# Sending expert outputs to their tokens' places tile by tile, in place of storing them sorted and gathering

## The edit

GpSimd no longer gathers. When a sparse tile's result lies in y_sb, GpSimd sends its 128 rows by one indirect transfer straight to the places of their tokens in a new DRAM array, y_home; SyncE's stores of y_sb go. When a group is done, SyncE loads each sequence's rows with one plain transfer into y_back. The places are found for each group by VectorE (`where`, `mark_lanes`, `mark_homes`, `owners`) and TensorE (`own_places`): marks of lane and tile are multiplied and summed, and rows that no token owns go to spare places. TensorE's second transposition of a sequence (`xt2`) waits for `owners`, since both use the bank r_ps. The transposing load takes two sorted tiles at a time (buffers: 3 of two tiles for 5 of one). In the tail sparse tiles get every second slot, and the subtraction hid_lo of all sparse tiles there is VectorE's, of the others GpSimd's.

```diff
-XT, HR, HB, YR = 5, 5, 8, 6
+XT, HR, HB, YR = 3, 5, 8, 6
...
-        other = not ready or (a - TAIL) % 3 == 0
+        other = not ready or (a - TAIL) % 2 == 0
...
+def back_slot(g, row):
+    return Y_SLOT[LAST_RANK[g]] + 6 + row
 def combine_slot(g, row):
+    a = back_slot(g, 0) + 4 + 3 * row
+    return max(a, TAIL + 16 + row) if a >= TAIL else a
...
+LO_DVE = [i for i in HI_ACT if TILES[i][0] == SPARSE]
...
-            def store_y(r):
...
-                wait_read(sync, i)
-                sync.dma_start(y_sorted[g % 2][tile * P:(tile + 1) * P, :], y_sb[r % YR][:, :]).then_inc(y_stored[r % YR], 16)
+            def load_back(g, row):
+                if row == 0:
+                    for i in range(YR):
+                        sync.wait_ge(y_stored[i], 16 * len(range(i, LAST_RANK[g] + 1, YR)))
+                if g:
+                    sync.wait_ge(combined, combined_rows(g - 1, row))
+                first = 1 + token_tile(g, ROUTE_GROUPS[g][row], 0) * 2 * P
+                sync.dma_start(y_back[:, row * 2 * TT:(row + 1) * 2 * TT, :],
+                               y_home[g][first:first + 2 * TT * P, :].rearrange("(k p) n -> p k n", p=P)).then_inc(gathered[row], 16)
...
             def xt2(j):
                 pe.wait_ge(pack_ready, j + 1)
+                if owned_before(j + 1):
+                    pe.wait_ge(owners_ready, owned_before(j + 1))
...
+            def own_places(g, b):
+                pe.wait_ge(lanes_ready, 2 * g + 2)
+                pe.wait_ge(home_ready, g + 1)
+                pe.wait_ge(v_ready, min(b + 2, ROWS))
+                pe.wait_ge(x1_done, b)
+                pairs = [(q, c) for q in range(token_tile(g, ROUTE_GROUPS[g][0], 0), MAXN) for c in range(2)]
+                for q, c in pairs:
+                    mm = pe.matmul(r_ps[:, 0:GTILES[g]], in_lane[:, q, c, :], home_in[:, q, c, 0:GTILES[g]],
+                                   start=((q, c) == pairs[0]), stop=((q, c) == pairs[-1]))
+                mm.then_inc(own_done, 1)
...
+            def mark_lanes(g, c):
...
+                dve.tensor_tensor(in_lane[:, t0:MAXN, c, :], lane_no[:, :].unsqueeze(1).broadcast_to([P, n, P]),
+                                  lane_of[:, t0:MAXN, c].unsqueeze(2).broadcast_to([P, n, P]), ALU.is_equal).then_inc(lanes_ready, 1)
...
-            def gather(g, row, t, c):
...
-                pool.indirect_dma_start(out=y_back[:, back_rows(g, row) + 2 * t + c, :], out_offset=None, in_=y_sorted[g % 2],
-                                        in_offset=bass.IndirectOffsetOnAxis(ap=place[g][c][:, tile:tile + 1], axis=0)).then_inc(gathers_of(g, row), 16)
+            def send_home(r):
+                i = ROUTED_TILES[r]
+                _, g, tile, _ = TILES[i]
+                if tile == 0:
+                    pool.wait_ge(owners_ready, g + 1)
+                wait_read(pool, i)
+                pool.indirect_dma_start(out=y_home[g], out_offset=bass.IndirectOffsetOnAxis(ap=owner[g][:, tile:tile + 1], axis=0),
+                                        in_=y_sb[r % YR][:, :], in_offset=None).then_inc(y_stored[r % YR], 16)
```

More of the change, by code:

```diff
@@ L74 @@
 S_PREFIX, S_DISPATCH, S_SCATTER = 23, 24, 27
+S_WHERE, S_LANES, S_VALUES, S_OWN, S_OWNERS = 1, (2, 4), 5, 14, 15
+E_WHERE, E_LANES, E_VALUES, E_OWN, E_OWNERS = 0, (1, 2), 4, 7, 8
 E_COPYO, E_OUT, E_RES, E_POW2, E_APPLY2, E_XHI, E_XLO = 1, 3, 3, 4, 5, 7, 8
@@ L175 @@
 BATCHES = batches()
+LOADS = [range(RANK[TILES.index((SPARSE, g, k, None))], RANK[TILES.index((SPARSE, g, min(k + 1, GTILES[g] - 1), None))] + 1)
+         for g in range(len(ROUTE_GROUPS)) for k in range(0, GTILES[g], 2)]
+LOAD_OF = {r: n for n, ranks in enumerate(LOADS) for r in ranks}
 def row_slots():
     out = []
-    for r, i in enumerate(ROUTED_TILES):
-        g = TILES[i][1]
+    for n, ranks in enumerate(LOADS):
+        g = TILES[ROUTED_TILES[ranks[0]]][1]
         a = scatter_slot(g, SCATTERS[g]) + 1
-        if r >= XT:
-            a = max(a, GU_SLOT[ROUTED_TILES[r - XT]] + 1)
+        if n >= XT:
+            a = max(a, GU_SLOT[ROUTED_TILES[LOADS[n - XT][-1]]] + 1)
         out.append(max(a, out[-1]) if out else a)
@@ L192 @@
 LAST_RANK = [RANK[LAST_TILE[SPARSE, g]] for g in range(len(ROUTE_GROUPS))]
[L195 to L212, removed]
+def back_slot(g, row):
+    return Y_SLOT[LAST_RANK[g]] + 6 + row
 def combine_slot(g, row):
[L216 to L220, removed]
+    a = back_slot(g, 0) + 4 + 3 * row
+    return max(a, TAIL + 16 + row) if a >= TAIL else a
 END = max(END, combine_slot(len(ROUTE_GROUPS) - 1, 0) + 3)
 HI_ACT = [i for i, a in enumerate(HID_SLOT) if a >= TAIL + 2]
-_gathering = {a for slots in GATHER_SLOT for a in slots}
-LO_DVE = [i for i in HI_ACT if HID_SLOT[i] + 1 in _gathering or GATHER_SLOT[-1][-1] <= HID_SLOT[i] <= GATHER_SLOT[-1][-1] + 3]
+LO_DVE = [i for i in HI_ACT if TILES[i][0] == SPARSE]
 HI_DVE = [i for i in range(NT) if i not in HI_ACT]
@@ L263, in scatters_at, with backs_at @@
             for k in [a - scatter_slot(g, 0)] if 0 <= k < SCATTERS[g]]
-def gathers_at(a):
-    return [(g, k // (2 * TT), k // 2 % TT, k % 2) for g in range(len(ROUTE_GROUPS))
-            for k, slot in enumerate(GATHER_SLOT[g]) if slot == a]
+def backs_at(a):
+    return [(g, row) for g, rows in enumerate(ROUTE_GROUPS) for row in range(len(rows)) if back_slot(g, row) == a]
 def combines_at(a):
@@ L281, in prep_at, with owners_at, owned_before @@
     return e if 0 <= e < EXP and off == 0 else None
+def owners_at(a, in_rows, in_tail):
+    b, s = divmod(a, SLOTS)
+    for g, rows in enumerate(ROUTE_GROUPS):
+        if b == rows[-1] + 2 and s == (in_rows if b < ROWS else in_tail):
+            return g
+    return None
+def owned_before(b):
+    return sum(rows[-1] + 2 <= b for rows in ROUTE_GROUPS)
 def sine_attention_moe_kernel(nc, x, wq, bq, wk, bk, wv, bv, wo, bo, wgu, wd, wr, rb, ident, out):
@@ L340, in sine_attention_moe_kernel @@
         w_hi, w_lo = ([sb(f"{n}{k}", [P, EXP, P], F16) for k in range(PIECES)] for n in ("w_hi", "w_lo"))
-        xt = [sb(f"xt{i}", [P, 2, P], F16) for i in range(XT)]
+        xt = [sb(f"xt{i}", [P, 2, 2 * P], F16) for i in range(XT)]
         gate = [sb(f"gate{i}", [P, HID]) for i in range(2)]
@@ L346, in sine_attention_moe_kernel @@
         y_sb = [sb(f"y_sb{i}", [P, DM]) for i in range(YR)]
-        y_back = sb("y_back", [P, MAXN * 2 + SCATTERS[-1], DM])
+        y_back = sb("y_back", [P, MAXN * 2, DM])
         stage = [y_back[:, :, :].rearrange("p t n -> p (t n)")[:, i * WCOLS:(i + 1) * WCOLS] for i in range(2)]
@@ L367, in sine_attention_moe_kernel @@
         lane = sb("lane", [P, P])
+        sorted_to, tile_raw, tile_of, lane_of = (sb(n, [P, MAXN, 2]) for n in ("sorted_to", "tile_raw", "tile_of", "lane_of"))
+        lane_no, home = sb("lane_no", [P, P]), sb("home", [P, MAXN, 2])
+        in_lane, home_in = sb("in_lane", [P, MAXN, 2, P], F16), sb("home_in", [P, MAXN, 2, MAXT], F16)
+        spare, unowned = sb("spare", [P, MAXT]), sb("unowned", [P, MAXT])
+        owner = [sb(f"owner{i}", [P, MAXT], U32) for i in range(len(ROUTE_GROUPS))]
         q_three, k_three = (dram(n, (P, 3, SEQ), F16) for n in ("q_three", "k_three"))
@@ L371, in sine_attention_moe_kernel @@
         x_sorted = [dram(f"x_sorted{i}", (MAXT * P, 2 * DM), F16) for i in range(2)]
-        y_sorted = [dram(f"y_sorted{i}", (MAXT * P, DM), F32) for i in range(2)]
+        y_home = [dram(f"y_home{i}", (1 + (2 * MAXN + MAXT) * P, DM), F32) for i in range(len(ROUTE_GROUPS))]
         ld_x0, ld_x1, ld_x, ld_id, ld_qk, ld_wv, ld_small, ld_wo, ld_r = (
@@ L397, in sine_attention_moe_kernel @@
             sem(n) for n in ("ranked", "pos_ready", "place_step", "places_ready", "experts_ready", "shares_ready"))
-        cleared, scattered, gathered = sem("cleared"), sem("scattered"), sems("gathered", 3)
+        where_step, tiles_found, lanes_found, lanes_ready, in_tile_ready, home_ready, own_done, unowned_ready, owners_ready = (
+            sem(n) for n in ("where_step", "tiles_found", "lanes_found", "lanes_ready", "in_tile_ready", "home_ready", "own_done", "unowned_ready", "owners_ready"))
+        cleared, scattered, gathered = sem("cleared"), sem("scattered"), sems("gathered", 2)
         xt_loaded, y_stored = sems("xt_loaded", XT), sems("y_stored", YR)
@@ L441, in wait_read @@
                 engine.wait_ge(d_read, READ_DVE.index(i) + 1)
[L443 to L448, removed]
         def scattered_by(g):
-            return 16 * (GATHERS_BEFORE[g] + SCATTERS[g])
+            return 16 * sum(SCATTERS[:g + 1])
         @block.sync
@@ L500, in stage_weights, with load_rows @@
                                wd[e].rearrange("(c p) n -> p c n", p=P)).then_inc(staged[e % 2], 16)
-            def load_rows(r):
-                _, g, tile, _ = TILES[ROUTED_TILES[r]]
+            def load_rows(n):
+                ranks = LOADS[n]
+                _, g, tile, _ = TILES[ROUTED_TILES[ranks[0]]]
                 sync.wait_ge(scattered, scattered_by(g))
-                if r >= XT:
```

(82 more changed lines are left out.)

## What the kernel has to compute

```python
x = x + attn(layernorm(x))      # attn = sin(30 * (Q K^T) / sqrt(8)) V, 16 heads of 8, then Wo
h = layernorm(x)                # 4096 tokens x 128
out = expert(h, shared)         # silu(h Wg^T) * (h Wu^T) Wd^T, hidden 256
probs = sigmoid(h Wr^T + rb)    # 8 experts
scores, idx = top_k(probs, 2)
for e in range(8):
    out = out + cw[..., e:e+1] * expert(h, e)   # cw: the score where e is chosen, else 0
x = x + out
```

## The kernel as it stood

| what | value |
|---|---|
| time, median of 3 runs | 539.33 us (535.32 to 541.92) |
| the profiled execution's own time, and its span in the profile | 541.27 us, 539.5 us |
| mean granted TensorE clock | 0.952 of full speed |
| TensorE matmul, busy | 458.7 us (85%) |
| ScalarE, VectorE, GpSimd, busy | 358.2, 286.5, 243.8 us |
| chain that ended last | PE 61%, issue 12%, DVE 9%, ACT 5%, POOL 4% |
| software-dynamic queue (indirect transfers) | 3584 packets, 7.35 MB |

### One profiled run, no edit

How to read it: one execution, slowest core, us unless ns; L and a number is a source line. 1 busy time by engine, 2 the same in 40 slices (tenths; PEclk the granted TensorE clock), 3 DMA queues, 4 the chain that set the end, 5 groups by cost and what they waited for, 6 DMA issues and landing times.

```text
span 539.5 us, 13958 instructions
## 1 busy us (share of the span) xinstructions
PE 458.7 (85%) x4648; PEld 241.4 (45%) x4648; DVE 286.5 (53%) x1039; ACT 358.2 (66%) x559; POOL 243.8 (45%) x333
## 2 busy tenths in 40 slices
PE   3899989999759999998998999989887899439773
PEld 1221233333213444544443545444435787319663
DVE  5865645237331546574636575645365653117855
ACT  2789899898548877876766877867662665117441
POOL 4523513104730323268766322578666544740621
PEclk9999999999959999999998999999999999859977
DMA  5069498280317345814186257311232232211111
GB/s 151 1 157 235 133 274 219 84 208 10 117 45 192 70 121 122 165 52 136 48 212 129 68 153 176 69 55 50 59 83 72 56 86 65 80 49 42 47 45 30
DMA packets 83764, 56.17 MB, mean 104 GB/s; under 512 B 30321, under 2 KB 78065, under 8 KB 83697
## 3 DMA queue, kind: packets, MB, share of 16 engines
q1 hardware_dynamic: 79392, 47.74, 34.8%
q0 software_dynamic: 3584, 7.35, 4.7%
q10 hardware_dynamic: 720, 0.20, 0.2%
HBM read 22.62 MB, written 27.13 MB: 92 GB/s over the span
## 4 chain that ended last, share of the span: by engine, by line
PE 61%; issue 12%; DVE 9%; ACT 5%; POOL 4%; another core or an unknown queue 3%; DMA 3%; SPq 1%; ACTq 0%; DVEq 0%; POOLq 0%
PE o_ps L636 15%; PE score L623 11%; PE g_ps L731 4%; PE g_ps L733 4%; PE g_ps L732 3%; PE d_ps L746 3%; PE score L731 2%; ACT attn L853 2%; PE score L733 2%; POOL x_sorted L1371 2%; PE score L732 2%; PE d_ps L748 2%; PE d_ps L747 2%; DVE hid L1158 1%
## 5 line engine op out<-in xcount | busy, mean ns | idle before, releaser
L853 ACT ACTIVATE attn<-score 128x1024 f32<-128x1024 f32 x256 | 256.2, 1027 | 67.7 <-PE score L623 55.9
L1363 POOL TENSOR_TENSOR hid_lo<-hid,hid_hi 128x256 f16<-128x256 f32 x119 | 81.7, 688 | 207.1 <-DVE hid_hi L1165 149.0
L636 PE MATMUL o_ps<-attn,vals 128*32 128x512 f32 x1024 | 141.9, 616 | 4.8 <-ACT attn L853 2.5
L623 PE MATMUL score<-queries,keys 64*128 64x512 f16 x512 | 98.6, 391 | 11.6 <-ACT attn L853 8.8
L1158 DVE SCALAR_TENSOR_TENSOR hid<-g_ps,gate 128x256 f32<-128x256 f32 x102 | 43.2, 423 | 97.8 <-ACT gate L874 73.9
L623 PEld LDWEIGHTS score<-queries,keys 64*128 64x128 f16 x512 | 24.1, 93 | 130.6 <-issue 77.3
L874 ACT ACTIVATE gate<-g_ps 128x256 f32<-128x256 f32 x102 | 39.3, 385 | 44.7 <-PE g_ps L733 18.9
L731 PE MATMUL g_ps<-xt,w_hi 128*128 128x128 f16 x272 | 51.9, 221 | 4.1 <-DVE hid L1158 4.1
L732 PE MATMUL g_ps<-xt,w_hi 128*128 128x128 f16 x272 | 51.7, 220 | 0.0
L733 PE MATMUL g_ps<-xt,w_lo 128*128 128x128 f16 x272 | 51.7, 220 | 0.0
L746 PE MATMUL d_ps<-w_hi,hid_hi 128*128 (+1 forms) x200 | 40.6, 226 | 3.7 <-issue 1.7
(11 more groups left out here) (215 smaller groups left out, 988.6 us busy)
## 6 DMA issues: line engine op xcount, KB each, us to landing
y_sorted<-y_sb SPq DMA_DIRECT2D x84, 64.0 KB
q_four<-q_parts SPq DMA_DIRECT2D x14, 256.0 KB
queries<-q_four SPq DMA_DIRECT2D x14, 256.0 KB
k_four<-k_minus SPq DMA_DIRECT2D x14, 256.0 KB
keys<-k_four SPq DMA_DIRECT2D x14, 256.0 KB
x_sorted<-zeros SPq DMA_DIRECT2D x2, 1472.0 KB, 10.8
queries<-q_three SPq DMA_DIRECT2D x14, 192.0 KB
keys<-k_three SPq DMA_DIRECT2D x14, 192.0 KB
```

The source lines that it names most:

```text
L623: mm = pe.matmul(score[h][:, i, :], keys[b % 2][rows, 2 * j + h, kt * P:(kt + 1) * P], queries[b % 2][rows, 2 * j + h, :], start=True, sto ...
L636: mm = pe.matmul(o_ps[32 * i:32 * i + 32, :], vals[b % 2][:, kt, h:h + 32], attn[k % RING][:, i, :], start=(k == 0), stop=(k == UNITS - 1))
L853: act.activation(attn[k % RING][:, 2 * (u % 2):2 * (u % 2) + 2, :], score[u % 2][:, :, :], ACT.Sin, scale=SIN_SCALE).then_inc(sined, 1)
L1363: pool.tensor_tensor(hid_lo[i % HB][:, :], hid[i % HR][:, :], hid_hi[i % HB][:, :], ALU.subtract).then_inc(lo_by_pool, 1)
```

## A guess before measuring

TensorE was taken to bound the kernel through the attention rows, the change acting mostly in the tail. Gain 14 us less 6 us added work is 8, plus 3 for the clock: 539.3 - 11 = 528 us, range 513 to 545.

## Timing with the edit

| what | before | after |
|---|---|---|
| time, median of ten runs each | 540.62 us (534.62 to 546.94) | 527.38 us (525.51 to 532.78) |
| span of the profiled execution | 539.5 us | 527.1 us |
| last sine starts | 401.78 us | 421.35 us |
| from there to the end of the span | 137.7 us | 105.8 us |

What follows compares the result with a forecast made beforehand.

Steps and rivals of the forecast that it cites:

- The cause of the gain: Tail after the last sine: gathers issued back to back by GpSimd starve TensorE of instructions; the change removes both bursts.
- The size of the gain: Tail: about 16 us lost beside sixteen gathers, 4 us beside the last eight; 20 - 6 = 14 us gained.
- a better clock: Tail: a denser tail at a better clock may give 3 us more.
- What the sends leave of the stall: Tail: about twenty sends, every second slot, some 3 us apart, leave 6 us of the loss.
- find room: GpSimd's sends, like VectorE's marks, were said to find room; no time was reckoned for them.
- The added work of TensorE and VectorE: TensorE: 56 small matmuls to find owners, some 4 us, and perhaps 2 us of second-transposition waits; VectorE's marks find room.
- The closing chain: After the last sparse tile: send, load, combining, each near 5 us, replace eight gathers and combining; dense tiles cover, about even.
- The rival: Tail: each send starves TensorE like a gather; 20 us stay, 6 and 6 us added, 551 us; slower by over 2%: 0.14.
- starving TensorE of instructions: Tail: the prediction's reading of matmuls each waiting 0.44 to 1.15 us on nothing named, beside gathers 1.25 us apart.

## Looking back

### Why the prediction was right in its sum and wrong in its terms

528 us were forecast and 527.38 us measured, with the right main cause of the gain. That the sum came out so near is luck: a gain twice as large as forecast (32 us for 17) was met by a loss three times as large (19.6 us for 6).

- **The cause of the gain: right, and shown.** The prediction held that the tail's gathers, issued back to back by GpSimd, kept TensorE from issuing matmuls. With those 24 gathers replaced by plain loads of as many bytes, and nothing else changed, the kernel before took 516.0 us instead of 542.5 us (ratio 0.954), and its tail was 26.4 us shorter. With the gathers kept but given every second slot it took 527.9 us, and TensorE ran 92 to 94 matmuls in 5 us while they started 2.0 us apart, and 9 to 41 once they started 1.25 to 1.3 us apart.
- **The size of the gain: too small.** The prediction put the loss at 20 us, 16 for the sixteen gathers of the third group and 4 for the last eight, left 6 us of it to the sends, and allowed 3 us for a better clock: 17 us in all. The tail became 32 us shorter. Counted in matmuls from the last sine on, the kernel before took 39.3 us from the 700th to the 1000th, through the first burst, and the kernel with plain loads 21.6 us; from the 1000th to the 1340th, through the second, it was 29.6 against 21.1 us. So the bursts cost about 18 and 8.5 us, and the second was the term put too low by half. The first was reckoned from 450 to 480 us alone, at the rate of the 20 us that followed. That rate was fair: 181 matmuls in 14 us, and the kernel with plain loads ran 381 in its 30 us. But the 20 us themselves still held the end of the stall, 17 matmuls from 480 to 485 us at half clock. The clock belongs to the same term: it fell to 0.50, the lower of its two levels (1.2 GHz), while matmuls came singly with pauses of mostly 0.4 to 1.4 us, and was back at 1.00 only from 490 us. What the tail gained beyond the 26.4 us was not separated; the new order of its tiles, with hid_lo on another engine, may be part of it, since with these two lines alone the kernel before, in a single run, reached its 700th matmul 5.7 us sooner, ahead of any gather of the tail.
- **What the sends leave of the stall: about what was kept for it.** 6 us were kept for about twenty sends some 3 us apart. There are 36 after the last sine, most of them some 2 us or more apart and a few in pairs 1.3 us apart. TensorE's pauses that nothing in the profile ends add up, from the last sine to the end, to 24.6 us before, 5.5 us after and 1.4 us with plain loads for the gathers. Where the sends are 2.0 us apart, from 470 to 480 us, TensorE runs 93 or 94 matmuls in 5 us; but one pause of 1.3 us, at 482.9 us, lies beside such sends too.
- **GpSimd's sends "find room": wrong, and the main error.** In the rows of attention a send comes for every sparse tile, and the scatters of the next group fall into the same slots. Two scatters, a send and a hid_lo take 4.39 us of GpSimd, for two slots that took 3.2 us. GpSimd works in order, so the hid_lo that TensorE waits for, the root for the normalization and the scatters themselves all come late. The last sine started at 421.35 us instead of 401.78 us. With the sixteen colliding sends replaced by plain stores of SyncE to a spare array, it started at 405.64 us and the kernel took 508.3 us. The prediction gave no row for the room. GpSimd's busy share was 45% of the span, but that is an average: in those slots two scatters and a hid_lo already took 3.1 us of every 3.2 us. The gathers of before had been placed around exactly those slots.
- **The added work of TensorE and VectorE: no visible cost.** 6 us were reckoned for own_places, the small matmuls that find the owners, and the waits on owners. Sixteen of these matmuls took 0.58 us, though one group of them stood 3.9 us behind VectorE. The kernel with colliding sends stored plainly has all that work, and its last sine, at 405.64 us, lies among those of the four kernels that have none of it, 401.78 to 407.34 us. Those four do the same work up to there, so the loss of 19.6 us is itself uncertain by that spread: 14 to 19.6 us.
- **The closing chain, "about even": from a row read wrongly.** It was reckoned with 5 us for the landing of a gather. That line of the tile y_back counts plain loads of weights in the first 70 us, and no run shows what a gather takes to land. From the start of the last matmul to the end of the span it was 6.0 us before and 3.9 us after.
- **The rival, every send stalling TensorE like a gather, for 551 us:** did not happen; the pauses fell from 24.6 to 5.5 us with more sends than there had been gathers in the tail.

What is not settled is how the gathers hold TensorE up. Shown are pauses ahead of single matmuls, of dense tiles as of sparse ones, with no releaser in the profile, nearly all while indirect transfers start about 1.25 us apart. Nor does TensorE alone stand: beside runs of three or four such transfers ScalarE waited 2.86 us before and 3.39 us after for something that the profile puts on an unknown queue. The Trainium skill, in Runtime: NRT & Kernel Launch, section Instruction fetch mechanics, says that instructions come in blocks of 16 KiB, each 256 instructions, by a DMA queue of the sequencer's own, and that the cost of crossing a block is mostly hidden. The block size agrees with the page of before for one instruction queue (41 packets, 0.67 MB), while the other's 27 packets are half as large (0.21 MB). By that account a late block alone would give one long pause, not pauses between single matmuls, so the prediction's "starving TensorE of instructions" remains a reading.

The main cause of the outcome, then: the tail gained 32 us, most of it (26.4 us when the gathers alone were replaced) because the long runs of indirect transfers 1.25 us apart are gone from it, and the rows gave 19.6 us back, 15.7 us of it because sends come on top of scatters there and overfill GpSimd.

### What to carry to other kernels

Look at when an engine's operations fall, not at its busy share: an operation that moves from a free stretch into slots that another stage already fills delays all that stands behind it in program order. Beside dense streams of small matmuls, try spreading indirect transfers, and look for pauses without a releaser next to them. And when a loss is reckoned against a neighbouring stretch, check in finer windows that this stretch is itself undisturbed. A landing time listed under a tile may belong to other transfers of that tile: look at the window in question alone.

### What the runs showed of the hardware

- Gathers of 128 rows of 512 bytes that started 2.0 us apart left TensorE at 92 to 94 matmuls in 5 us; at 1.25 to 1.3 us apart it fell to between 3 and 43. With starts by turns 1.3 and 1.8 us apart it was 33 to 40 at the worst. Plain loads of the same bytes by SyncE left 1.4 us of pauses without a releaser in the whole tail, where the gathers had left 24.6 us.
- Beside runs of three or four indirect transfers 1.25 to 1.3 us apart ScalarE stood idle too, 2.86 us up to 382.99 us before and 3.39 us up to 382.46 us after, with only an unknown queue named as what ended it.
- An indirect transfer mostly holds GpSimd for 0.94 to 0.99 us and another 0.3 us ahead of the next. The Trainium skill, in Perfetto Trace Analysis, section DMA Instruction — SWDGE (GPSIMD), says that the profile's end of such an instruction is the end of the writing of descriptors and not of the movement of the data. The trace of after agrees for a scatter: its instruction, at 388.06 us, took 0.96 us, and in the chain of waits from 352 to 392 us what waited for it went on 2.26 us after its start, 1.3 us behind the instruction's end:

```profile
388.06 2.26 DMA x_sorted<-x_pack,place2b
```
